# An attention and mixture-of-experts layer on eight cores: where second-layer weights are cast to bf16, and which engine transposes x and the gate's halves

## The edit

W2 is no longer cast in DRAM during attention: the gathers of the expert stage read the f32 weights and cast on the way into SBUF. W1 keeps its DRAM cast, so 32 casts remain, spread over the same time. The output projection's weights are cast on their way into SBUF during the third-last block. The DMA transposes of x (64 chunks) and of the gate's high and low halves (32) become jobs of TensorE (X and Y, 8 transposes each), each with one VectorE copy out of a shared PSUM bank. The zero fill of the routed rows moves behind the start of the second pair.

```diff
         def with_prep(g):
             ps = pieces(0, g) + pieces(1, g)
             if g + 1 >= NG:
-                return ps
+                return ps + [("store", g)]
             out = []
             for i in range(4):
                 out.append(("prep", g + 1, i))
+                if i >= 1:
+                    out.append(("X", 0, 4 * g + 4 + i - 1, 0))
                 out += ps[i * 18 // 4:(i + 1) * 18 // 4]
+            out.append(("X", 0, 4 * g + 7, 0))
+            out.append(("store", g))
             return out
 
         for i in range(4):
             self.slots[0].items.append(("prep", 0, i))
+        for i in range(4):
+            self.slots[0].items.append(("X", 0, i, 0))
         for g in range(4):
             self.slots[g].items += with_prep(g)
         bounds = [u0, u0 + 11, u0 + 11 + 27, u0 + 11 + 27 + 43]
@@ -121,8 +127,12 @@
             b = g0 + 15 * ch
             self.slots[b].items.append(("gload", ch))
             self.slots[b + 6].items.append(("gdve", ch))
-            self.slots[b + 14].items.append(("gtr", ch))
-            self.slots[b + 22].items.append(("G", 0, ch, 0))
+            self.slots[b + 9].items.append(("Y", 0, ch, 0))
+            self.slots[b + 11].items.append(("Y", 1, ch, 0))
+            self.slots[b + 14].items.append(("gst", ch))
+            self.slots[b + 15].items.append(("G", 0, ch, 0))
+        for c_ in range(NB):
+            self.slots[u0 + per + 4 + 5 * c_].items.append(("zero", c_))
         b = g0 + 15 * NCH + 24
         self.slots[b].items.append(("gmax",))
         self.slots[b + 1].items.append(("R", 0, 0, 0))
...
                             g_.indirect_dma_start(
                                 xsort_sp[:, :], IndirectOffsetOnAxis(slot_i[:, ch:ch + 1], 0),
                                 XSB[ch % 4], None).then_inc(s_xsc[ch % 4], 16)
-                    n0, n1 = (ph - 1) * 64 // 7, ph * 64 // 7
+                    n0, n1 = (ph - 1) * 32 // 7, ph * 32 // 7
                     for ci in range(n0, n1):
                         w.wait_ge(s_pv, P.per * ph + (ci - n0) * P.per // (n1 - n0))
-                        r = (ci % 32) * 128
-                        dst, srcw = (w1qb, w1q) if ci < 32 else (w2qb, w2q)
-                        g_.dma_start(dst[r:r + 128, :], srcw[r:r + 128, :]).then_inc(s_cast, 16)
+                        r = ci * 128
+                        g_.dma_start(w1qb[r:r + 128, :], w1q[r:r + 128, :]).then_inc(s_cast, 16)
 
             @blk.sync
             def _(sy):
...
                                  (rmsb, rms_bc), (gf, gate_t)):
                     sy.dma_start(dst[:], src).then_inc(s_cst, 16)
-                w.wait_ge(s_ini, 1)
-                for c_ in range(NB):
-                    sy.dma_start(xsort_sp[c_ * 128:(c_ + 1) * 128, :],
-                                 OT[:, 7 * TOWN:7 * TOWN + D]).then_inc(s_zf, 16)
                 for sl in P.slots:
                     for it in sl.items:
-                        if it[0] == "prep":
-                            g, i = it[1], it[2]
-                            s_ = 4 * g + i
-                            w.wait_ge(s_xn, s_ + 1)
-                            if g >= NR:
-                                w.wait_ge(s_pj, P.fin[P.use_last[g - NR]] + 1)
-                                w.wait_ge(s_xst, 16 * (g - NR + 1))
-                            sy.dma_start_transpose(
-                                XT[g % NR][:].rearrange("p (c t) -> p c t", c=8)[:, :, i * 128:(i + 1) * 128],
-                                XN[s_ % NXN][:]).then_inc(s_tp[i], 16)
+                        if it[0] == "zero":
+                            w.wait_ge(s_ini, 1)
+                            sy.dma_start(xsort_sp[it[1] * 128:(it[1] + 1) * 128, :],
+                                         OT[:, 7 * TOWN:7 * TOWN + D]).then_inc(s_zf, 16)
+                        elif it[0] == "prep":
+                            s_ = 4 * it[1] + it[2]
                             if s_ + NXR < 4 * NG:
                                 load_x(s_ + NXR)
-                            if i == 3 and g >= 1:
-                                store_group(g - 1)
-                            if i == 3 and g == NG - 1:
-                                store_group(g)
+                        elif it[0] == "store":
+                            g = it[1]
+                            w.wait_ge(s_pjev, P.fin[("X", 0, 4 * g + 3)] + 1)
+                            sy.dma_start(xnt_sp[g * 128:(g + 1) * 128, :], XT[g % NR][:]).then_inc(s_xst[g % NR], 16)
                         elif it[0] == "reread":
                             n_ = it[1]
                             w.wait_ge(s_pj, P.fin[P.use_last[n_ - NR]] + 1)
-                            w.wait_ge(s_xst, 16 * NG)
+                            for i in range(NR):
+                                w.wait_ge(s_xst[i], 16 * len(range(i, NG, NR)))
                             sy.dma_start(XT[n_ % NR][:], xnt_sp[(n_ % NG) * 128:(n_ % NG + 1) * 128, :]
                                          ).then_inc(s_rr[n_ % NR], 16)
                         elif it[0] == "gload":
...
                             if ch >= 2:
                                 w.wait_ge(s_hl, ch - 1)
                             sy.dma_start(XG[ch % 2][:], own_rows(x_str, ch)).then_inc(s_gx[ch % 2], 16)
-                        elif it[0] == "gtr":
+                        elif it[0] == "gst":
                             ch = it[1]
                             w.wait_ge(s_hl, ch + 1)
-                            if ch >= 2:
-                                w.wait_ge(s_pj, P.fin[("G", 0, ch - 2)] + 1)
-                            for k in range(2):
-                                sy.dma_start_transpose(HLT[ch % 2][k].rearrange("p (c t) -> p c t", c=8),
-                                                       HL[ch % 2][k][:]).then_inc(s_ht[ch % 2], 16)
                             sy.dma_start(xs2_sp[ch * 128:(ch + 1) * 128, :], HL[ch % 2][0][:]
                                          ).then_inc(s_hs[ch % 2], 16)
                         elif it[0] == "xload":
...
                             ins = t.matmul(ps[:, c * 128:(c + 1) * 128], OB[g % 2][:, c * 128:(c + 1) * 128],
                                            idb[:], start=True, stop=True)
+                    elif kind == "X":
+                        w.wait_ge(s_id, 16)
+                        w.wait_ge(s_xn, g + 1)
+                        for cd in range(8):
+                            ins = t.transpose(ps[:].bitcast(BF16)[:, cd * 128:(cd + 1) * 128],
+                                              XN[g % NXN][:, cd * 128:(cd + 1) * 128], idb[:])
+                    elif kind == "Y":
+                        w.wait_ge(s_hl, g + 1)
+                        for cd in range(8):
+                            ins = t.transpose(ps[:].bitcast(BF16)[:, cd * 128:(cd + 1) * 128],
+                                              HL[g % 2][p][:, cd * 128:(cd + 1) * 128], idb[:])
                     elif kind == "G":
-                        w.wait_ge(s_ht[g % 2], 32 * (g // 2 + 1))
+                        w.wait_ge(s_pjev, P.fin[("Y", 1, g)] + 1)
                         hiT = HLT[g % 2][0].rearrange("p (c t) -> p c t", c=8)
                         loT = HLT[g % 2][1].rearrange("p (c t) -> p c t", c=8)
                         for cd in range(8):
...
                         if p == 7:
                             w.wait_ge(s_zf, 16 * NB)
                         ins = v.tensor_copy(OT[:, p * TOWN + g * 512:p * TOWN + (g + 1) * 512], ps[:])
+                    elif kind == "X":
+                        gx = g // 4
+                        if gx >= NR:
+                            w.wait_ge(s_pj, P.fin[P.use_last[gx - NR]] + 1)
+                            w.wait_ge(s_xst[gx % NR], 16 * (gx // NR))
+                        ins = v.tensor_copy(
+                            XT[gx % NR][:].rearrange("p (c t) -> p c t", c=8)[:, :, (g % 4) * 128:(g % 4 + 1) * 128],
+                            ps[:].bitcast(BF16).rearrange("p (c t) -> p c t", c=8))
+                    elif kind == "Y":
+                        if g >= 2:
+                            w.wait_ge(s_pj, P.fin[("G", 0, g - 2)] + 1)
+                        ins = v.tensor_copy(HLT[g % 2][p], ps[:].bitcast(BF16))
                     elif kind == "G":
                         ins = v.tensor_copy(Lg[:, g * NE:(g + 1) * NE], ps[:, 0:NE])
                     elif kind == "R":
...
-                sy.wait_ge(s_woc, 16)
-                sy.dma_start(wob[:], wob_sp).then_inc(s_wol, 16)
                 for b in range(NB):
                     if b + 2 < NB:
                         load_xt(b + 2)
@@ -836,8 +843,10 @@
             @blk.gpsimd
             def _(g_):
                 last_row = g_.to_reg(NE * 512 - 1)
-                g_.wait_ge(s_cast, 16 * 64)
+                g_.wait_ge(s_cast, 16 * 32)
                 for b in range(NB):
+                    if b == NB - 3:
```

(49 more changed lines are left out.)

## The computation

```python
x = L0_attn_x                                    # (2, 8192, 1024) f32
xn = layernorm(x)
# attention: 16 heads of 64, causal
q, k, v = split(reshape(xn @ w_qkv))             # w_qkv (1024, 3072)
attn = softmax(where(causal, q @ k.T / sqrt(1024), -1e30)) @ v
a = attn @ w_o                                   # (1024, 1024)
# top-1 mixture of 8 experts, F = 4096
xr = xn * rsqrt(mean(xn * xn) + 1e-6) * rms_w
s = softmax(xr @ gate_w.T);  e = argmax(s)
y = (silu(xr @ W1[e] + b1[e]) @ W2[e] + b2[e]) * max(s)
return x + a + y
```

## Baseline

| | |
|---|---|
| time, median of 3 runs | 3018.49 us (3013.21 to 3023.77) |
| the profiled execution | 3015.65 us; span of its slowest core 3014.0 us |
| spans of the 8 cores | 2938.1 to 3014.0 us, granted clock 0.869 to 0.881 |
| busy | PE 2139.3, ACT 1433.0, DVE 634.0, POOL 293.9 us |
| 150 to 300 us | PE 118.3, DVE 84.5, ACT 96.0 us busy |
| 500 to 1000 us | PE 272.1 us busy, granted clock 0.76 |
| 2300 to 2600 us | PE 277.0 us busy, granted clock 1.00 |
| one expert block, from the addition of its second bias to the next | 2346.32 to 2376.74 us, 30.4 us |
| a cast of 2048 KB of W1, of W2, issue to landing | 23.7, 26.7 us |

### Its profile

How to read it: one execution, slowest core, us unless ns; L and a number is a source line. 1 busy time by engine, 2 the same in 40 slices (tenths; PEclk the granted TensorE clock), 3 DMA queues, 4 the chain that set the end, 5 groups by cost and what they waited for, 6 DMA issues and landing times. The chain is left out here.

```text
span 3014.0 us, 64462 instructions; the slowest of 8 cores (2938.1 to 3014.0 us)
## 1 busy us (share of the span) xinstructions
PE 2139.3 (71%) x25538; PEld 1406.5 (47%) x25538; DVE 634.0 (21%) x1674; ACT 1433.0 (48%) x1957; POOL 293.9 (10%) x339
## 2 busy tenths in 40 slices
PE   0678863366557796347777877877549989989997
PEld 0455532244334554135444554543336666666663
DVE  1555131122222421022121221221000000000005
ACT  1357953245345675236565665677513333333330
POOL 0000000000000010000000000000023333323311
PEclk9999987678778898678898888987779999999998
DMA  9999479679879659999999999999986987599109
GB/s 225 259 258 236 131 134 82 107 134 162 163 157 165 169 188 138 133 163 168 150 149 164 162 156 164 168 118 111 126 283 240 290 274 261 197 295 307 51 26 341
DMA packets 210928, 543.02 MB, mean 180 GB/s; under 512 B 151584, under 2 KB 152336, under 8 KB 183824
## 3 DMA queue, kind: packets, MB, share of 16 engines
q0 software_dynamic: 40480, 301.93, 53.1%
q1 hardware_dynamic: 170160, 236.98, 31.4%
HBM read 850.21 MB, written 187.96 MB: 344 GB/s over the span
## 5 line engine op out<-in xcount | busy, mean ns | idle before, releaser
L558 ACT ACTIVATE apt<-pss 128x1024 bf16<-128x1024 f32 (+1 forms) x1120 | 1099.3, 1007 | 851.2 <-PE pss L444 803.5
L490 PE MATMUL psj<-axt,awp 128*128 128x512 bf16 x1024 | 335.7, 430 | 390.3 <-DMA axt<-xnt_sp 196.9
L463 PE MATMUL pso<-avp,apt 128*128 128x65 bf16 x8704 | 487.1, 200 | 110.3 <-issue 64.4
L463 PEld LDWEIGHTS pso<-avp,apt 128*128 128x128 bf16 x8704 | 410.9, 102 | 278.2 <-issue 204.6
L444 PE MATMUL pss<-aqt,akt 64*128 64x512 bf16 (+3 forms) x2560 | 461.7, 377 | 36.9 <-ACT apt L558 27.6
L932 ACT ACTIVATE mhs<-mph,mb 128x128 bf16<-128x128 f32 x736 | 251.7, 367 | 464.5 <-PE mph L881 436.6
L881 PE MATMUL mph<-mxt,mw 128*128 128x128 bf16 x5888 | 355.0, 221 | 86.9 <-DMA mw<-w1qb,mwi 47.1
L881 PEld LDWEIGHTS mph<-mxt,mw 128*128 128x128 bf16 x5888 | 340.9, 99 | 112.1 <-issue 96.2
L498 PE MATMUL psj<-awp,axt 128*128 128x128 bf16 x4096 | 318.9, 226 | 35.5 <-DVE akt L606 18.4
L894 PE MATMUL mpy<-mw,mhs 128*128 128x512 bf16 x1472 | 333.0, 382 | 14.7 <-DMA mw<-w2qb,mwi 14.7
L490 PEld LDWEIGHTS psj<-axt,awp 128*128 128x128 bf16 x1024 | 71.6, 102 | 525.0 <-issue 506.5
(11 more groups left out here) (96 smaller groups left out, 682.9 us busy)
## 6 DMA issues: line engine op xcount, KB each, us to landing
axt<-xnt_sp SPq DMA_DIRECT2D x96, 1024.0 KB, 19.0
w1qb<-w1q POOLq DMA_DIRECT2D x32, 2048.0 KB, 23.7
w2qb<-w2q POOLq DMA_DIRECT2D x32, 2048.0 KB, 26.7
axr<-x_str SPq DMA_DIRECT2D x80, 512.0 KB, 6.0
xnt_sp<-axt SPq DMA_DIRECT2D x16, 1024.0 KB, 7.5
ysort_sp<-mys SPq DMA_DIRECT2D x23, 512.0 KB
mw<-x_str SPq DMA_DIRECT2D x16, 512.0 KB
out<-mw SPq DMA_DIRECT2D x16, 512.0 KB, 11.5
```

The source lines that it names most:

```text
L463: ins = t.matmul(ps_o[h][:, c * 65:(c + 1) * 65], PT[u % NPT][:, a:a + 128], VPv[x.p % 2][:, kb, h, 0:65], start=(x.first and c == 0), sto ...
L490: ins = t.matmul(ps[:], wv[:, cd, 128:256], xt[:, cd, :], start=(cd == 0), stop=(cd == 7))
L558: s.activation(PT[u % NPT][:].rearrange("p (h q) -> p h q", h=2)[:, :, 0:n], ps_s[u % 2][:].rearrange("p (h q) -> p h q", h=2)[:, :, 0:n], ...
```

## Timing with the edit

Change in run time: -9.6%.

The changed kernel takes 2740.51 us (median of 10 runs, 2715.45 to 2819.66); in the same comparison the kernel before took 3028.67 us (10 runs, 3006.92 to 3124.11). The ratio is 0.9039, 95% interval 0.8993 to 0.9085: 288 us less. Some runs of every kernel here fall in a slower state, with a lower granted clock on some cores; the medians are over all runs and the ratios over the others alone.

What follows compares the result with a forecast made beforehand. The prediction took TensorE to be held up by transfers in attention, with the price in the expert stage: 3018 - 270 (attention) + 195 (expert loading) = 2943 us, range 2830 to 3070.

Steps and rivals of the forecast that it cites:

- the time that the casts cost: Attention, 300 to 2200 us: with half the cast traffic, 120 of TensorE's 197 us of waits for re-read x are won.
- a lower clock after the change: Attention: some of the 338 us gained returns as other waits and a lower clock, so 270 us are counted.
- 158 us at the gate: Attention: TensorE's waits on DMA-transposed gate halves and on VectorE behind the gate chain, 158 us, should nearly vanish.
- 60 us at the start: First 300 us: about 60 of 110 us of waits for DMA-transposed x won, as TensorE transposes and VectorE copies are added.
- The expert stage was predicted at 195 us lost: Expert stage: slower loading costs 168 us of stalls at 7 switches and 27 us at the first load.
- 13 forecast: Expert stage: a casting gather into SBUF lies between 12.4 and 16.3 us, taken as 13 us.
- 24 forecast: Expert switches: an expert's last quarter lands at 81 us instead of 54, wanted at about 57: 24 us stall each.
- the first load: Start of the expert stage: the first expert's load takes 27 us more.
- forecast: 270: Attention: gains make 338 us, of which 270 us are counted after other waits and a lower clock.
- The rival named in the prediction: Expert stage: casting gathers cost 16.3 us, 300 us lost, attention yields only 220, 3098 us; chance of slower 0.24.

## Review

### Why the prediction was wrong

**The main cause of the gain is the 32 casts that no longer run during attention, and they were priced too low.** The prediction put the time that the casts cost at 120 us, a share of the 196.9 us for which TensorE waited for re-read groups of x. With nothing but W2's casts left out, attention ended 423 us earlier (2119 to 1696 us, mean of the eight cores). This is the step that failed. The wait itself fell by 162 us, to 35.1 us, not far from the 120 taken, but it was only one of the ways in which full DMA engines hold a kernel up:

- In a pair of 221 us before, the DMA engines were 0.94 busy, 66.4% of 16 engines with nine casts. The sum should have been made there: 32 casts at 16.3 us (the prediction's own figure) are 522 us of engine time, the right size for the 423 us won, but no more than that: with half of the casts gone, five casts in a pair of 165 us held 32.8% of the engines, only 10.8 us each. Issued as quarter-size pieces, all 64 casts let pairs 4 to 6 run in 169 to 179 us instead of 274, 235 and 233, but piled up 263 us of waiting ahead of the experts, and the kernel gained only 1.6% (2954 us). There the smaller packets changed who waits, and the casts had to be paid for all the same.
- In the last pair no transferred tile is waited for, and it still went from 163 to 128 us (core 1 before, core 0 after). TensorE's waits on nothing that the profile shows ("issue") fell from 27.5 to 0.8 us, and its busy time for the same work from 118.3 us at a granted clock of 0.84 to 102.1 at 1.00. A sum over the re-reads' waits has no term for either.
- Less idle time went with a higher clock. In two pairs alike in work, TensorE was busy for 175.1 us at a granted clock of 0.87 where it idled for 46 us, and for 157.7 us at 1.00, the 2.4 GHz level, where it idled for 7: 17 of the 56 us between them. The Trainium skill, in "TensorE: Matmul & The Clock Gate", section "What's actually happening", says that the default state is throttled and that activity releases the throttle; this pair agrees. The prediction expected the reverse, a lower clock after the change, and took 68 us off its gains for that and for new waits. The mean clock of the cores rose from about 0.87 to 0.93.
- The gate's transfers stood among the casts. With only the casts of W2 and w_o moved and the gate untouched, TensorE's wait on its transposes fell from 93.5 to 33.2 us.

**The transposes were credited with 158 us at the gate and 60 us at the start.** The waits vanished as forecast, but the time was mostly the casts' to give. With all casts kept, the gate's halves by TensorE alone ended attention 88 us earlier (2119 to 2031; 2921 us against 3012 in all), and with x by TensorE and the zero fill moved as well only 46 us earlier (2073; 2964 us). On top of the moved casts of W2 and w_o, both transposes give 14 us of attention (1672 to 1658) and take 16 us back in the rest, neither clear of the spread among the cores; the two kernels' times, ratios 0.9113 and 0.9039 to before, have intervals that overlap. At the start, the second pair begins 8 us earlier (392 to 384 us), not 60. Of the 109.8 us of waits, 75.0 were one wait, for the first transposed chunk; TensorE's first work now begins at 30.1 us, when the first normalised chunk is there. Yet the first pair begins only 21 us earlier (133 to 112), and that comes from the cast of w_o: it begins at 131 to 133 us wherever that cast stays and at 112 or 113 wherever it is gone, whichever engine transposes x. Then the first pair takes 273 us instead of 259, and in the first 300 us TensorE waited 57.3 us (35.4, 12.1, 8.7 and 1.1) for VectorE's copies of transposed x.

**The expert stage was predicted at 195 us lost, and lost 185** (829 to 1014 us between the kernel with bf16 gathers and no W2 casts, and the one with casting gathers). This step held, with its mechanism. A casting gather takes 12.1 to 12.5 us by the software queue's rate, against 13 forecast and 6.2 for a plain one. From the first expert block to the last the mean of the cores grew by 169 us, 24.2 at each of 7 switches against 24 forecast, and the first load cost 20 us (72 to 92 from the end of attention to the end of block 1) against 27. On one core TensorE waited 150.7 us for W2's gathers and 15.2 for W1's at the switches, and 27.8 for W2's at the first load. Beside the kernel before, the first load does not show, as that kernel issued its first gather only after its last cast and waited up to 43.2 us for it (102 us to the end of block 1).

**The sum.** In attention: W2's casts 423, w_o's cast 24, the transposes 14, together 461 us (forecast: 270). Taken in the other order the transposes come first with 46 and the casts follow with 415. In the rest: 24 won as no W2 cast is waited for (853 to 829), 185 lost to casting gathers, 16 lost with the transposes, whose cause stays open, together 177 us. The difference is 284 us, and the medians differ by 288. The rival named in the prediction, in which a casting gather takes the full 16.3 us and the kernel gets slower, did not come about: it took 12.5.

### What to carry to other kernels

Where the DMA engines are over 0.9 busy in a stretch, price a transfer that is taken out by the engine time it held, as a queue's share says it, and not by the compute engine's waits on one tile: those waits were only one of several delays. The held time (522 us here, for 423 won) is nearer a bound than a forecast, as it shrinks when the engines get room. Taking out work pays less and less, 13.2 us for each of the first 32 casts and 3.8 for each of the second 32, with TensorE busy for 157.7 of the 165 us of a pair in between; and a transfer moved rather than removed is paid where it lands, here 185 us. Making transfers finer changes who waits, and before it is done it must be known what then waits for the backlog.

### What the runs showed of the hardware

- The engine time of a cast of 2.1 MB from f32 to bf16, DRAM to DRAM, is no constant. With nothing else but casts back to back it held all 16 DMA engines for 17.8 us (98.0% of 163 us for 18.78 MB, the last pair before), in quarter-size pieces for 19 (9.2 us a MB); beside re-reads it held them for 16.3 us in the pair with nine casts and 10.8 in the pair with five. Why is open; all eight cores cast at once. A casting gather from DRAM into SBUF took 12.1 to 12.5 us for the same size, a plain bf16 gather 6.2.
- Turns between queues. Before, a packet of the software queue held an engine for 3.3 us (66.4% of 221 us on 16 engines over 719 packets), one of the hardware queue for 0.43 us, and a re-read of 1 MB landed in 17.8 us; with fewer casts a software packet held it for 2.2 us (32.8% of 165 us over 400 packets) and a re-read landed in 7.4. The Trainium skill, in "DMA: Bandwidth & Descriptors", section "Queues, rings and completion order", says that each engine goes round the queues that have work and drains a whole packet before it switches. The run with quarter-size cast packets (0.53 us each where casts ran alone) agrees: re-reads landed in 14.5 us instead of 19.0 over attention, TensorE no longer waited for them, and the casts' time to landing reached 237.1 us.
- TensorE's idle time before the value matmuls for which the profile shows no cause ("issue") fell with the casts, from 64.4 us in 23 waits before, to 24.5 after and 0.2 without any cast. With all casts in quarter-size pieces it was 23.0 us, and the longest single one 2.7 us instead of 4.9. The same DMA engines carry an instruction queue (18 packets in the pair of 221 us, 0.5% of the engines), and instructions that come late behind long packets would explain it; no run isolates it.
